# Expert weights and closing rows of 28 experts moved in portions of four inside the loop of block row loads

### Which function is being tuned?

```python
B, S, Hd = x.shape
xf = x.reshape(-1, Hd)                                    # 2048 x 256
tidx, tw = _route(xf.astype(jnp.float32), router_w, correction_bias)   # 8 of 64 experts a token
combine = jnp.zeros((T, E), xf.dtype).at[jnp.arange(T)[:, None], tidx].add(tw.astype(xf.dtype))

def body(acc, ew):
    wu, wd, c = ew                                        # 256 x 128, 128 x 256
    return (acc + c[:, None] * (relu2(xf @ wu) @ wd), None)
routed, _ = jax.lax.scan(body, jnp.zeros_like(xf), (up_w, down_w, combine.T))
shared = relu2(xf @ shared_up_w) @ shared_down_w
return (routed + shared).reshape(B, S, Hd)
```

### What does the change do?

Experts are now taken in groups of four (`FOUR`). Ahead of the loop only the first nine groups (36 experts) have their weights loaded and their regions closed. The other seven groups (28 experts, 7.3 MB of weights and 5.5 MB of empty rows) are closed and loaded inside the loop of block loads, one group behind each fourth pair, with a semaphore for each group. Since every expert has at least one block (the tables give it one before the change too), block n belongs to expert n or an earlier one, so the loads of pair p wait for the closing of group 2p // 4, and TensorE's multiplications for its weights. The place of the shared expert moves from experts 58 to 61 to experts 60 to 63. Two of the scatters of the early tiles move from the cross attention's part of the program to the mixture's.

```diff
+        s_w = [ctx.enter_context(nc.semaphore(f"m_w{f}")) for f in range(E // FOUR - AHEAD + 1)]
+        s_pad = [ctx.enter_context(nc.semaphore(f"m_pad{f}")) for f in range(E // FOUR - AHEAD + 1)]
...
                 load_experts(SH0, E, SHARED, S["m_wsh"])
-                for e in range(0, SH0, 4):
-                    load_experts(e, e, min(4, SH0 - e), S["m_w"])
-                load_experts(SH0 + SHARED, SH0 + SHARED, E - SH0 - SHARED, S["m_w"])
+                def close_regions(first, count):
+                    row = nc.values_load_multi_w_load_instructions(
+                        pads[0:1, first:first + count], engines=(mybir.EngineType.SP,), min_val=0, max_val=DUMP - P,
+                        skip_runtime_bounds_check_because="a region holds all the rows of an expert and P more")[1]
+                    for e in range(count):
+                        sp.dma_start(xs_dram[bass.ds(row[e], P), :], routing.no_row[:]).then_inc(s_pad[max(0, (first + e) // FOUR - AHEAD + 1)], 16)
+
+                for f in range(AHEAD):
+                    load_experts(FOUR * f, FOUR * f, FOUR, s_w[0])
                 sp.wait_ge(S["r_pads"], 1)
-                for e in range(E):
-                    if e % 32 == 0:
-                        rows = nc.values_load_multi_w_load_instructions(...)[1]
-                    sp.dma_start(xs_dram[bass.ds(rows[e % 32], P), :], routing.no_row[:]).then_inc(S["m_padded"], 16)
-                sp.wait_ge(S["m_sd"], NT // 2)
-                load_experts(SH0, SH0, SHARED, S["m_wlast"])
+                for first in range(0, FOUR * AHEAD, 3 * FOUR):
+                    close_regions(first, 3 * FOUR)
 
                 sp.wait_ge(S["r_table"], 1)
+                sp.wait_ge(s_pad[0], 16 * FOUR * AHEAD)
                 sp.wait_ge(g_scatter, 16 * NT * K_TOP)
-                sp.wait_ge(S["m_padded"], 16 * E)
                 for p in range(PAIRS):
...
+                    if 2 * p % FOUR == 0 and AHEAD <= 2 * p // FOUR < E // FOUR:
+                        sp.wait_ge(s_pad[2 * p // FOUR - AHEAD + 1], 16 * FOUR)
                     for u in range(2):
                         sp.dma_start(x_in[:, p % XRING, u, :], xs_dram[bass.ds(rows[2 * (p % 16) + u], P), :]).then_inc(s_x[p % XRING], 16)
+                    if p % 4 == 0 and AHEAD + p // 4 < E // FOUR:
+                        f = AHEAD + p // 4
+                        close_regions(FOUR * f, FOUR)
+                        if f == SH0 // FOUR:
+                            sp.wait_ge(S["m_sd"], NT // 2)
+                        load_experts(FOUR * f, FOUR * f, FOUR, s_w[f - AHEAD + 1])
...
-                pe.wait_ge(S["m_w"], 48 * (-(-SH0 // 4) + 1))
+                pe.wait_ge(s_w[0], 48 * AHEAD)
...
-                        if p == SH0 // 2:
-                            pe.wait_ge(S["m_wlast"], 48)
+                        if 2 * p % FOUR == 0 and AHEAD <= 2 * p // FOUR < E // FOUR:
+                            pe.wait_ge(s_w[2 * p // FOUR - AHEAD + 1], 48)
...
-SORTED_EARLY = 72
+SORTED_EARLY = 70
...
-SH0 = E - SHARED - 2
+SH0 = E - SHARED
+FOUR, AHEAD = 4, 9
```

More of the change, by code:

```diff
@@ L1304, in mixture @@
                                 "r_sel r_rank r_idx r_given r_expert r_expertT r_tables r_of_block r_table r_pads r_x2_out "
-                                "m_wsh m_w m_wlast m_su m_sr m_sq m_sd m_sy m_ss0 m_ss1 m_x2 m_padded "
+                                "m_wsh m_su m_sr m_sq m_sd m_sy m_ss0 m_ss1 m_x2 "
                                 "m_in0 m_in1 m_in2 m_in3 m_in4 m_in5 m_T m_xT m_U m_R m_Th m_Q m_D m_pick m_goal m_Y "
                                 "m_to0 m_to1 m_to2 m_to3 m_to4 m_to5 m_acc m_base m_total m_y80 m_y81 m_y82 m_y83 m_var m_rstd m_final m_store")
+        s_w = [ctx.enter_context(nc.semaphore(f"m_w{f}")) for f in range(E // FOUR - AHEAD + 1)]
+        s_pad = [ctx.enter_context(nc.semaphore(f"m_pad{f}")) for f in range(E // FOUR - AHEAD + 1)]
         s_x = [S[f"m_in{b}"] for b in range(XRING)]
@@ L1332, in _ @@
                 load_experts(SH0, E, SHARED, S["m_wsh"])
-                for e in range(0, SH0, 4):
-                    load_experts(e, e, min(4, SH0 - e), S["m_w"])
-                load_experts(SH0 + SHARED, SH0 + SHARED, E - SH0 - SHARED, S["m_w"])
-                sp.wait_ge(S["r_pads"], 1)
-                for e in range(E):
-                    if e % 32 == 0:
-                        rows = nc.values_load_multi_w_load_instructions(
-                            pads[0:1, e:e + 32], engines=(mybir.EngineType.SP,), min_val=0, max_val=DUMP - P,
-                            skip_runtime_bounds_check_because="a region holds all the rows of an expert and P more")[1]
-                    sp.dma_start(xs_dram[bass.ds(rows[e % 32], P), :], routing.no_row[:]).then_inc(S["m_padded"], 16)
-                sp.wait_ge(S["m_sd"], NT // 2)
-                load_experts(SH0, SH0, SHARED, S["m_wlast"])
+                def close_regions(first, count):
[6 more added lines that the diff above has]
+                    load_experts(FOUR * f, FOUR * f, FOUR, s_w[0])
+                sp.wait_ge(S["r_pads"], 1)
+                for first in range(0, FOUR * AHEAD, 3 * FOUR):
+                    close_regions(first, 3 * FOUR)
                 sp.wait_ge(S["r_table"], 1)
+                sp.wait_ge(s_pad[0], 16 * FOUR * AHEAD)
                 sp.wait_ge(g_scatter, 16 * NT * K_TOP)
-                sp.wait_ge(S["m_padded"], 16 * E)
                 for p in range(PAIRS):
```

### What did one profiled run look like?

The page is one execution under the profiler, slowest core; times in us unless marked ns, Lnnn a source line. Parts: engine busy times, 40 slices in busy tenths (PEclk is TensorE's granted clock), DMA queues, the critical chain, the costliest instruction groups (busy, mean ns, idle before and its releaser), DMA issues. The chain is left out here.

```text
span 1506.0 us, 22573 instructions
## 1 busy us (share of the span) xinstructions
PE 1228.6 (82%) x6688; PEld 630.3 (42%) x6688; DVE 919.5 (61%) x3619; ACT 785.7 (52%) x1497; POOL 500.3 (33%) x429
## 2 busy tenths in 40 slices
PE   3548799999999999999999985887970699999933
PEld 2331343344333334333332341222550588888822
DVE  2309588766878677778768879942500355455447
ACT  1351456765666665666666663675320366656600
POOL 1523104120223300223300000477760277777720
PEclk9875799999999999999999997999895799999967
DMA  7597105332325402324411120244999977777475
GB/s 267 170 294 221 42 1 141 91 88 87 88 70 133 144 15 73 87 80 123 130 43 33 44 58 1 82 155 154 364 374 355 315 235 236 235 235 238 131 294 223
DMA packets 141673, 231.54 MB, mean 154 GB/s; under 512 B 22874, under 2 KB 121317, under 8 KB 139504
## 3 DMA queue, kind: packets, MB, share of 16 engines
q1 hardware_dynamic: 119520, 172.66, 37.5%
q0 software_dynamic: 17408, 42.00, 7.5%
q10 hardware_dynamic: 4624, 15.41, 3.1%
HBM read 143.00 MB, written 95.37 MB: 158 GB/s over the span
## 5 line engine op out<-in xcount | busy, mean ns | idle before, releaser
L1123 ACT ACTIVATE probs<-ps 128x512 f32<-128x512 f32 (+1 forms) x832 | 472.0, 600 | 278.8 <-PE ps L906 276.9
L859 PE MATMUL ps<-k_flat,q_aug 96*128 96x401 bf16 (+1 forms) x1024 | 332.6, 352 | 54.9 <-DVE mx L868 31.7
L868 DVE CUSTOM_DVE_ANT_0 ps<-ps,spare 128x401 f32<-128x401 f32 (+1 forms) x512 | 280.1, 605 | 130.7 <-PE ps L859 129.2
L906 PE MATMUL ps<-q_aug,k_flat 99*128 99x512 bf16 (+1 forms) x832 | 315.6, 389 | 38.6 <-ACT probs L1123 14.2
L868 DVE CUSTOM_DVE_ANT_0 ps<-ps,bias 128x401 f32<-128x401 f32 (+1 forms) x512 | 280.1, 605 | 86.4 <-PE ps L859 85.2
L859 PEld LDWEIGHTS ps<-k_flat,q_aug 96*128 96x128 bf16 x1024 | 100.7, 99 | 337.1 <-DVE mx L868 233.3
L1590 POOL DMA_INDIRECT y_dram<-qk,goals x192 | 190.8, 994 | 120.5 <-ACT qk L1565 77.8
L919 PE MATMUL ps<-probs,v_aug 128*17 128x512 f32 (+1 forms) x1664 | 223.1, 609 | 0.9 <-ACT probs L1123 0.5
L906 PEld LDWEIGHTS ps<-q_aug,k_flat 99*128 99x128 bf16 (+1 forms) x832 | 81.9, 100 | 175.6 <-ACT probs L1123 108.3
L868 DVE DVE_READ_ACCUMULATOR2_ANT mx<- 128x1 f32 x1024 | 145.1, 142 | 0.0
L1656 DVE SCALAR_TENSOR_TENSOR spare<-columns,of_block,arena 128x64 f32<-128x64 f32 x384 | 86.4, 280 | 80.0 <-DMA arena<-xs_dram 80.0
(11 more groups left out here) (257 smaller groups left out, 1406.0 us busy)
## 6 DMA issues: line engine op xcount, KB each, us to landing
arena<-xs_dram SPq DMA_DIRECT2D x192, 192.0 KB
k_flat<-k_dram SPq DMA_DIRECT2D x16, 1200.8 KB, 8.5
w_flat<-y_dram SPq DMA_DIRECT2D x4, 4096.0 KB, 26.0
arena<-in_mask SPq DMA_DIRECT2D x16, 800.5 KB, 5.0
xs_dram<-no_row SPq DMA_DIRECT2D x64, 192.0 KB, 2.5
k_dram<-parts SPq DMA_DIRECT2D x24, 384.0 KB, 4.2
w_flat<-in_up_w SPq DMA_DIRECT2D x32, 256.0 KB, 8.8
w_flat<-in_down_w SPq DMA_DIRECT2D x16, 512.0 KB, 8.8
```

Source lines behind the costliest of these rows:

```text
L859: nc.tensor.matmul(ps[:, n % MAX_BANKS, 0:w], q_aug[0:ROWS, group % SLOTS, j, t * P:(t + 1) * P], k_aug[0:ROWS, group % SLOTS, j, c0:c0 + ...
L868: nc.vector.tensor_tensor_reduce(out=ps[:, n % MAX_BANKS, 0:w], in0=ps[:, n % MAX_BANKS, 0:w], in1=bias[z % 2][:, t, c0:c0 + w], scale=1.0 ...
L906: last = nc.tensor.matmul(ps[0:w, bk, :], k_aug[:, group % SLOTS, j, k * P:k * P + w], q_aug[:, group % SLOTS, j, :], start=not masked, st ...
L1123: nc.scalar.activation(probs[0:KW[k], n % PRING, :], ps[0:KW[k], score_bank(n), :], ACT.Exp, scale=HD ** -0.5).then_inc(S["s_exp"], 1)
```

### How fast was the old version?

| what | before |
|---|---|
| median of three runs | 1508.13 us |
| the profiled execution: its time, its span | 1507.8 us, 1506.0 us |
| PE busy, share of the span | 1228.6 us, 82% |
| DVE busy | 919.5 us, 61% |
| ACT busy | 785.7 us, 52% |
| POOL busy | 500.3 us, 33% |
| moved by DMA | 231.54 MB, mean 154 GB/s |
| chain that ended last: PE, SP's queue, DMA | 12%, 7%, 3% of the span |
| L1327 and L1329 (SP, weights), L1342 (SP, closing rows) on that chain | 4%, 2%, 2% of the span |

### What was predicted before the run?

The prediction took DMA and the sync engine's issuing to bound the kernel where the change acts. A start 38 us earlier less 20 us paid back in the loop saves 18 us: 1490 us, between 1475 and 1505.

### Faster or slower?

New time over old: 0.9883, so faster.

| | before | after |
|---|---|---|
| median | 1508.5 us (4 runs, 1506.97 to 1513.87) | 1492.01 us (4 runs, 1488.96 to 1494.77) |
| ratio to before | | 0.9883, 95% interval 0.9852 to 0.9913 |
| the profiled execution: time, span | 1507.8 us, 1506.0 us | 1488.96 us, 1487.2 us |
| PE busy | 1228.6 us, 82% | 1232.5 us, 83% |
| moved by DMA | 231.54 MB | 231.54 MB |

The kernel became faster by 1.2%, some 16.5 us, with the same bytes.

A forecast was written before the change was run, and what follows sets the result against it.

The forecast's parts named there:

- The earlier start: Ahead of the loop: it starts some 38 us earlier than at 1172 us, with the last scatter landing near 1134.
- the last condition of the loop: Before the loop's start: sync engine through with closings by about 1121 us, leaving the scatters, landing near 1134, to wait for.
- What the loop gives back: In the loop's first 28 pairs: 20 us of the earlier start are paid back.
- The split of these 20 us: In the loop's first 28 pairs: about 16 us for transfers beyond free DMA time, 4 us for issues and scatters.
- free DMA time: In the loop's first 28 pairs, about 68 us: 17 us free at a 0.75 share, for 33 us of transfers.
- The scatters of results: In the loop: GpSimd's scatters slow from 1.28 us spacing toward 1.49; 4 us added for these and sync-engine issues together.
- The rival: In the loop: block loads queue behind portions, TensorE waits 33 us plus some 12, ending at 1515 us; no separate chance given.

### Why was the prediction right?

The main cause of the outcome: 28 experts' weights and closing rows were taken out of a stretch in which TensorE had nothing to do, so the loop of block loads starts 36 us earlier (first transpose 58.5 us behind the start of the late scatters, 94.4 before), and half of that, 18.5 us, is given back in the loop's first 32 pairs (101.5 us against 83.1), where the moved transfers meet block loads and scatters in DMA and in the sync engine's queue. Of the 18.5 us, 15.4 are time in which TensorE stands idle, most of it waiting for block loads (13.3 us behind the loop's start against 0.8 before), and 3.1 are more busy time for the same 553 matmuls, at a mean granted clock of 0.89 against 0.94 of 2.4 GHz. The rest of the loop and the close took 244.9 us against 245.1. The forecast was 1490 us, between 1475 and 1505; 1492.0 was measured. The mechanism held: an earlier start, less a price in the loop. That both terms came within 2 us is in part luck, because the parts of each were off.

- **The earlier start** was forecast at 38 us and measured at 36. The forecast had the sync engine through with 36 closings at 1,121 us, at the spacing of 0.57 us that 64 closings had before; they were issued from 1099.1 to 1133.0 us, 0.97 us each, some of them held for up to 1.1 us, beside a DMA share of 1.06 between 1,100 and 1,120 us. That was 12 us late. It made the scatters the last condition of the loop; the chain of the changed kernel goes through the last closing store, which lands at 1135.5 us. But the forecast had allowed the last scatter until 1134 us, so the queue's 12 us hardly show. When that scatter, issued at 1128.5 us, landed is not shown. The forecast also took a block load that ends at 1179.7 us for the first; TensorE's first transpose, which waited for one, began at 1177.8. The sum doesn't use that.
- **What the loop gives back** was forecast at 20 us and measured at 18.5. That it comes from the weights and the closings together, and mostly from the weights, was shown: with no weight loads in the loop (and the blocks multiplied by another expert's) the first 32 pairs gave back 4.9 us and the kernel took 1480.1 us; with the closings alone in the loop they gave back 6.7 us, the start came only 19 us earlier, and the kernel took 1496.4 us.
- **The split of these 20 us** was where the forecast was mis-sized: 16 us for the bytes beyond the DMA time that the loop leaves free, 4 us for issues and scatters. Its free DMA time came from a share of 0.75 that is read from 1,200 to 1,300 us; in the loop's first 32 pairs, where the portions went, the share was 0.82 before the change, which leaves some 12 us free and not 17. With the loads of the weights cut to an eighth (6.4 of the 12.8 MB less, none of the issues), the rest of the bytes, 17 us, would fit by the forecast, and 4 us be given back. But 11.3 us were, in one trace, and the kernel's time fell by 11 us and not 16. And 70 more issues of almost no bytes cost 13 us, where a queue with room would have hidden them; 13.6 us of the chain that ended last went through them. So the sync engine's queue had little room left: before, it waited 25 us of the loop's first 71 for the ring; after, 7 of 91.
- **The scatters of results** are the open part of the 4 us. The forecast had the scatters issued more slowly, but in the loop's stretches without a stall they came every 1.29 us as before. In place of this, two of them took 6.9 and 6.1 us to land, and the chain of these pairs waited for both; before, it waited for none. No run changed the scatters or their buffers, so how much of the 18.5 us is theirs is not known.
- **What exactly the issues of the change itself cost** stays open. Issuing the same 21 weight loads from ScalarE made those pairs 8.7 us shorter in one trace, but its first three loads went out ahead of the loop, which began 2.8 us later, and the kernel's time, 1488.4 us, could not be told from the change's; leaving the loads out altogether, after their bytes had been cut to an eighth, made them 6.4 us shorter in one trace and changed the median by 1 us, which is within the noise. Queue time and transfer time may also mix, since an issue can be held: one of the same line lasted 2.29 us in one portion and 0.62 in another.
- **The rival**, that block loads queue behind each portion and the kernel ends at 1515 us, did not come true in its size. Its mechanism did in part: TensorE waited 13.3 us for block loads in the first 32 pairs, of the 45 us that the rival had. The second pair waited 7.56 us for its block load behind the first portion. But with the first portion held back until the ring of six pairs was filled, that wait fell to 0.76 us, one of 4.92 us appeared later, the waits still added up to 13.1 us, and the kernel took 1489.0 us, the same. So this order of the transfers did not matter to their sum.

### What carries over to other kernels?

Moving transfers out of a stretch in which the compute engines are idle into one in which they work gains the idle time that the transfers had caused; then subtract the DMA time that the new stretch does not have free, and, as a limit of its own, the time of the queue that issues them. Read both from the very stretch that receives the work: the DMA share (0.82 here, though the loop had 0.75 later on) and how long the issuing engine waits for the compute engines (25 us of 71). Here both were nearly used up, and neither holding the first portion back nor issuing the weights from another engine changed the time by more than the noise. Moving less is not better by itself either: with only the 5.5 MB of closing rows moved, less was given back, but the start came later and the kernel took 1496.4 us.

### What did the runs show that was not expected?

- Stores of one row of 1,536 bytes took 0.25 us each to issue and 0.32 us of the queue, and still cost 0.19 us of kernel time each (13 us for 70), beside a DMA share of 0.93.
- Closing stores came one each 0.57 us in the kernel before and one each 0.97 us after, with a median of 4.3 us from issue to landing against 2.5. In part this is because two loads of their start addresses (1.8 and 2.8 us) stand between 36 stores, where one (2.9 us) stood between 64. The rest is that the issue of a store itself took 0.57 us at the median and up to 1.13, where it had taken 0.33. The DMA share was 1.03 beside them after and 0.97 before, so the share alone hardly tells whether an issue will be held.
